# A convolution followed by token-major activations, GpSimd quantisation and a new instruction order

### What does this kernel compute?

```python
x = x + mlstm(layernorm(x), ctx, ctx)          # 8 heads of 32
h = layernorm(x)

def mlstm(q, k, v):
    ig, fg = gates(concat(q, k, v))            # per head
    log_D = tril(cs[:, None] - cs[None, :]) + ig;  D = exp(log_D - rowmax)
    C = (q_head @ k_head.T / sqrt(32)) * D
    n = max(abs(C.sum(-1)), exp(-rowmax))
    return norm_over_256(C / (n + 1e-6) @ v_head) * ln_scale

def act_quant(x):                              # one scale per token
    s = 127 / clip(max(abs(x), axis=-1), 1e-5)
    return clip(round(x * s), -128, 127) / s

def weight_quant(w):                           # one scale per matrix, values -1, 0, 1
    s = 1 / clip(mean(abs(w)), 1e-5)
    return clip(round(w * s), -1, 1) / s

h = act_quant(h) @ weight_quant(w1).T          # 256 -> 1024
h = silu(depthwise_conv3_over_tokens(h) + conv_b)
out = x + act_quant(h) @ weight_quant(w2).T    # 1024 -> 256
```

### What was edited?

Behind the convolution, each sequence's 128 tokens are transposed by TensorE, four chunks to a bank, so that the token is on the partition. ScalarE applies silu out of the bank into a buffer of four sequences (`tok`). The maximum is a reduction along memory, the scale is one number per partition, and GpSimd multiplies and adds the rounding constant in one instruction, per sequence. TensorE transposes back, ScalarE takes the constant off while it evicts to fp16, and the last product is done and stored per sequence. The hidden layer rotates through three banks in place of four. For chunks whose right tap is GpSimd's, ScalarE makes the product for the right tap first, the left tap gives the bank back, and GpSimd's addition follows. The weights' sums, their rounding and the norms ahead of the feed-forward part move to ScalarE; the two cuts of a weight matrix become one, and its transposes are fp32. The warm-up matmuls of the feed-forward part are removed, and all engines' orders are written out anew.

```diff
         qk_bank = [b_tr, b_dec, b_score[:, 0, :], b_score[:, 1, :]]
...
-        hid_bank = [b_hid[:, 0, :], b_hid[:, 1, :], b_score[:, 0, :], b_score[:, 1, :]]
+        hid_bank = [b_hid[:, 0, :], b_hid[:, 1, :], b_score[:, 0, :]]
+        tok_bank = [b_score[:, 1, :], b_dec[:]]
+        back_bank = [b_gate, b_tr]
+        out_bank = [b_cell[:, 0:D], b_cell[:, D:2 * D], b_cell[:, 0:D], b_cell[:, D:2 * D],
+                    b_cell[:, 0:D], hid_bank[0][:, 0:D], hid_bank[1][:, 0:D], hid_bank[2][:, 0:D]]
...
+        POOL_RIGHT = (1, 3, 5, 9, 11, 13)
+        DVE_RIGHT = [n for n in range(GROUPS * HC) if n not in POOL_RIGHT]
+        POOL_QUANT = (0, 1, 2, 3, 4, 5, 6, 7)
+        DVE_QUANT = ()
...
+            def hidden(n):
+                g, c = n // HC, n % HC
                 if c == 0:
...
+                    pe.wait_ge(w_ev, 4)
                     pe.wait_ge(xt_ready, SEQS * g + SEQS)
...
+                if n >= 3:
+                    pe.wait_ge(left_done, n - 2)
+                    if n - 3 in DVE_RIGHT:
+                        pe.wait_ge(right_done, DVE_RIGHT.index(n - 3) + 1)
...
+            def turn_hidden(q, i):
+                g, half = q // 2, q % 2
+                t = SEQS * q + i
+                if i == 0:
+                    pe.wait_ge(right_done, len([n for n in DVE_RIGHT if n < 4 * q + 4]))
+                    pe.wait_ge(right_added, len([n for n in POOL_RIGHT if n < 4 * q + 4]))
+                if t >= 2:
+                    pe.wait_ge(silu_done, t - 1)
+                elif t:
                     pe.wait_ge(decayed, 2 * B)
...
+                else:
+                    pe.wait_ge(cmat_ready, 2 * B)
+                for k in range(HC // 2):
+                    mm = pe.transpose(tok_bank[t % 2][:, k * P:(k + 1) * P],
+                                      hid[:, g, HC // 2 * half + k, i * S:(i + 1) * S], ident_f[:])
+                mm.then_inc(tok_psum, 1)
...
+            def turn_back(n, half):
+                if n in POOL_QUANT:
+                    pe.wait_ge(pool_quantised, POOL_QUANT.index(n) + 1)
+                else:
+                    pe.wait_ge(dve_quantised, DVE_QUANT.index(n) + 1)
+                if n:
+                    pe.wait_ge(hq_ready, 2 * n + half - 1)
+                else:
+                    pe.wait_ge(xt_ready, B)
+                    pe.wait_ge(w_ev, 8)
+                for k in range(HC // 2):
+                    c = HC // 2 * half + k
+                    mm = pe.transpose(back_bank[half][:, k * P:(k + 1) * P], tok[:, n % SEQS, c * P:(c + 1) * P],
+                                      ident_f[:])
+                mm.then_inc(back_psum, 1)
...
+            def ffn_out(n):
+                i = n % SEQS
+                pe.wait_ge(hq_ready, 2 * n + 2)
+                if n == 0:
                     pe.wait_ge(cell_step, 4 * B)
...
+                elif n in (2, 4):
+                    pe.wait_ge(result, n)
+                elif n > 4:
+                    pe.wait_ge(left_done, GROUPS * HC)
+                    pe.wait_ge(right_done, len(DVE_RIGHT))
+                for c in range(HC):
+                    mm = pe.matmul(out_bank[n], hq[:, c, i * S:(i + 1) * S], w2t[:, c, :],
+                                   start=c == 0 and n not in (1, 3), stop=c == HC - 1 and n not in (0, 2))
+                mm.then_inc(ffn_psum, 1)
...
+            turn_back(3, 0)
+            turn_hidden(2, 3)
+            turn_back(3, 1)
+            turn_hidden(3, 0)
+            ffn_out(1)
+            turn_hidden(3, 1)
+            turn_hidden(3, 2)
+            turn_hidden(3, 3)
+            ffn_out(2)
+            ffn_out(3)
+            turn_back(4, 0)
+            turn_back(4, 1)
+            turn_back(5, 0)
+            turn_back(5, 1)
+            ffn_out(4)
+            turn_back(6, 0)
+            turn_back(6, 1)
+            ffn_out(5)
+            turn_back(7, 0)
+            turn_back(7, 1)
+            ffn_out(6)
+            ffn_out(7)
...
+            def sum_weights(k):
+                act.wait_ge(w1_in if k == 0 else w2_in[k - 1], 16)
+                raw = w_raw[:, 0, :] if k == 0 else w_raw[:, 1, (k - 1) * HID:k * HID]
+                to = tok[:, 0:2, :].rearrange("p a n -> p (a n)") if k == 0 else tok[:, k + 1, :]
+                act.activation(to, raw, ACT.Abs, accum_out=w_abs[:, k:k + 1]).then_inc(w_sum, 1)
+            def round_weights(w):
+                act.wait_ge(w_factor, 1)
+                act.activation(w_raw[:, w, :], w_raw[:, w, :], ACT.Copy, bias=MAGIC,
+                               scale=w_scale[:, w:w + 1]).then_inc(w_rounded[w], 1)
...
+            def norm_mid(i):
+                act.wait_ge(rstd3, i // 2 + 1)
+                act.activation(xn[:, i, :], mid[:, i, :], ACT.Identity, bias=off3[:, i:i + 1],
+                               scale=rs3[:, i:i + 1]).then_inc(normed3, 1)
...
+            def silu(q, i):
+                half = q % 2
+                t = SEQS * q + i
+                act.wait_ge(tok_psum, t + 1)
+                if q == 2:
+                    act.wait_ge(back_psum, 2 * i + 2)
+                act.activation(tok[:, i, half * HID // 2:(half + 1) * HID // 2], tok_bank[t % 2],
+                               ACT.Silu).then_inc(silu_done, 1)
+            def round_back(n, half):
+                i = n % SEQS
+                act.wait_ge(back_psum, 2 * n + half + 1)
+                if n >= SEQS:
+                    act.wait_ge(ffn_psum, i + 1)
+                act.activation(hq[:, half * HC // 2:(half + 1) * HC // 2, i * S:(i + 1) * S],
+                               back_bank[half][:].rearrange("p (c s) -> p c s", c=HC // 2), ACT.Copy,
+                               bias=-MAGIC).then_inc(hq_ready, 1)
...
+            middle_tap(15)
+            silu(2, 0)
+            round_back(2, 0)
+            silu(2, 1)
+            round_back(2, 1)
+            silu(2, 2)
+            round_back(3, 0)
+            silu(2, 3)
+            silu(3, 0)
+            round_back(3, 1)
+            silu(3, 1)
+            silu(3, 2)
+            silu(3, 3)
+            round_back(4, 0)
+            round_back(4, 1)
+            round_back(5, 0)
+            round_back(5, 1)
+            round_back(6, 0)
+            round_back(6, 1)
+            round_back(7, 0)
+            round_back(7, 1)
...
+            def add_right(n):
+                k = POOL_RIGHT.index(n)
+                t = hid[:, n // HC, n % HC, :].rearrange("p (b s) -> p b s", b=SEQS)
+                r = right[:, k % 2, :].rearrange("p (b s) -> p b s", b=SEQS)
+                pool.wait_ge(right_ready, k + 1)
+                pool.wait_ge(left_done, n + 1)
                 pool.tensor_tensor(t[:, :, :S - 1], t[:, :, :S - 1], r[:, :, 1:], ALU.add).then_inc(right_added, 1)
...
+            def quantise(n):
+                pool.wait_ge(scale4, n // 2 + 1)
+                pool.tensor_scalar(tok[:, n % SEQS, :], tok[:, n % SEQS, :], q4[:, n:n + 1], MAGIC, ALU.mult,
+                                   ALU.add).then_inc(pool_quantised, 1)
...
+            add_right(9)
+            quantise(0)
+            quantise(1)
+            add_right(11)
+            quantise(2)
+            quantise(3)
+            add_right(13)
+            quantise(4)
+            quantise(5)
+            quantise(6)
+            quantise(7)
...
+            def cut_weights(w):
+                dve.wait_ge(w_rounded[w], 1)
+                dve.tensor_scalar(w_raw[:, w, :], w_raw[:, w, :], MAGIC - 1.0, MAGIC + 1.0, ALU.max,
+                                  ALU.min).then_inc(w_cut[w], 1)
...
+                if n in POOL_RIGHT:
+                    dve.wait_ge(right_ready, POOL_RIGHT.index(n) + 1)
...
+            def token_max(q, k):
+                g, half = q // 2, q % 2
+                dve.wait_ge(silu_done, SEQS * q + 2 * k + 2)
+                dve.tensor_reduce(mx4[:, g, 2 * k:2 * k + 2, half],
+                                  tok[:, 2 * k:2 * k + 2, half * HID // 2:(half + 1) * HID // 2], AX.X, ALU.max,
                                   apply_absolute_value=True).then_inc(absmax, 1)
...
+            def token_scale(g, k):
+                lo = SEQS * g + 2 * k
+                pair = slice(lo, lo + 2)
+                dve.wait_ge(absmax, 4 * g + 2 + k + 1)
+                step(dve.tensor_reduce(top4[:, pair], mx4[:, g, 2 * k:2 * k + 2, :], AX.X, ALU.max))
+                step(dve.tensor_scalar(deq4[:, pair], top4[:, pair], TINY, 1.0 / 127.0, ALU.max, ALU.mult))
+                dve.reciprocal(q4[:, pair], deq4[:, pair]).then_inc(scale4, 1)
+                dve_step.inc(dve.tensor_scalar(out4[:, pair], deq4[:, pair], w_mean[:, 1:2], None, ALU.mult))
...
+            token_max(2, 0)
+            token_max(2, 1)
+            finish(0)
+            finish(1)
+            token_max(3, 0)
+            token_scale(1, 0)
+            token_max(3, 1)
+            finish(2)
+            token_scale(1, 1)
+            finish(3)
+            finish(4)
+            finish(5)
```

(161 more changed lines are left out.)

725 lines of the change are left out of this document (283 added, 442 removed).

### What does the profiler show before the change?

How to read it: one execution, slowest core, us unless ns; L and a number is a source line. 1 busy time by engine, 2 the same in 40 slices (tenths; PEclk the granted TensorE clock), 3 DMA queues, 4 the chain that set the end, 5 groups by cost and what they waited for, 6 DMA issues and landing times.

```text
span 142.1 us, 1986 instructions; the slowest of 8 cores (139.5 to 142.1 us)
## 1 busy us (share of the span) xinstructions
PE 109.7 (77%) x651; PEld 78.6 (55%) x655; DVE 115.9 (82%) x248; ACT 84.4 (59%) x152; POOL 61.7 (43%) x89
## 2 busy tenths in 40 slices
PE   1649998968999899798989935597937449689390
PEld 1549996834764636466489402176523149578250
DVE  1158562997977999998999998979999999989922
ACT  1703349658773935494294378897758979418500
POOL 7520850150018386476737047306050799109200
PEclk9999999999999959999986999779999965999959
DMA  2999940000000000000000000000000000003104
GB/s 40 229 273 318 296 86 0 0 2 6 3 2 5 2 0 0 0 2 0 5 0 0 2 0 0 5 0 0 0 0 0 0 0 0 5 0 110 37 0 148
DMA packets 7225, 5.59 MB, mean 39 GB/s; under 512 B 2720, under 2 KB 6944, under 8 KB 7216
## 3 DMA queue, kind: packets, MB, share of 16 engines
q1 hardware_dynamic: 7040, 5.43, 13.4%
q10 hardware_dynamic: 176, 0.05, 0.4%
HBM read 4.39 MB, written 1.05 MB: 38 GB/s over the span
## 4 chain that ended last, share of the span: by engine, by line
DVE 47%; PE 21%; POOL 10%; ACT 7%; issue 6%; DMA 6%; DVEq 0%; SPq 0%; POOLq 0%; ACTq 0%
DVE hid L1249 11%; PE bank L378 6%; DMA ctx_rows<-in_ctx 6%; POOL rs L873 6%; DVE hid L1232 5%; PE bank L529 3%; DVE rows L1097 3%; DVE hid L1240 3%; DVE xn L1194 3%; PE score L448 2%; PE bank L460 2%; ACT hid L725 2%; DVE hid L1266 2%; ACT xn L708 2%; PE bank L365 2%
## 5 line engine op out<-in xcount | busy, mean ns | idle before, releaser
L872 POOL TENSOR_SCALAR ve<-mv 128x1 f32<-128x1 f32 (+2 forms) x14 | 4.2, 297 | 33.9 <-DVE mv L1157 22.9
L460 PEld LDWEIGHTS bank<-vals,cmat 128*128 128x128 f32 x128 | 15.4, 194 | 5.7 <-DVE hcell L1146 3.8
L448 PE MATMUL score<-q_heads,qk 128*128 128x512 f32 x32 | 17.4, 631 | 0.4 <-ACT q_heads L662 0.4
L1249 DVE TENSOR_REDUCE hid<-hid 128x512 f32<-128x2048 f32 (+1 forms) x6 | 17.4, 2904 | 0.1
L460 PE MATMUL bank<-vals,cmat 128*128 128x33 f32 x128 | 15.5, 277 | 2.3 <-DVE hcell L1146 1.3
L933 POOL TENSOR_TENSOR hid<-hid,q_rows 128x512 f32<-128x512 f32 x9 | 13.1, 1486 | 6.1 <-ACT q_rows L764 6.1
L928 POOL TENSOR_TENSOR hid<-hid,right 128x508 f32<-128x508 f32 x7 | 7.6, 1091 | 14.2 <-ACT right L733 14.2
L662 ACT ACTIVATE q_heads<-qk 32x256 f32<-32x256 f32 x32 | 13.2, 411 | 0.4
L341 PE MATMUL bank<-ident_f 128*128 128x128 f32 x64 | 10.2, 335 | 3.8 <-DVE hid L1249 3.8
L341 PEld LDWEIGHTS bank<-ident_f 128*128 128x128 f32 x64 | 10.2, 252 | 4.7 <-DVE hid L1249 4.3
L873 POOL TENSOR_TENSOR rs<-ve,half_neg 128x1 f32<-128x1 f32 (+2 forms) x14 | 12.1, 862 | 1.2
(11 more groups left out here) (148 smaller groups left out, 250.7 us busy)
## 6 DMA issues: line engine op xcount, KB each, us to landing
x_in<-in_x SPq DMA_DIRECT2D x2, 512.0 KB, 8.3
ctx_rows<-in_ctx SPq DMA_DIRECT2D x2, 512.0 KB, 9.2
hid<-in_w SPq DMA_DIRECT2D x1, 1024.0 KB, 14.1
hid<-in_w SPq DMA_DIRECT2D x2, 512.0 KB, 12.1
out<-mid SPq DMA_DIRECT2D x4, 256.0 KB, 2.2
keys<-part SPq DMA_DIRECT2D x18, 2.0 KB
ln_row<-in_ln_scale SPq DMA_DIRECT2D x1, 128.0 KB, 8.9
hid<-in_igate_w ACTq DMA_DIRECT2D x1, 24.0 KB
```

Source lines behind the costliest of these rows:

```text
L448: pe.matmul(b_score[:, c, :], qk[:, i, KC + c, :], q_heads[:, i % RING, c].rearrange("p r s -> p (r s)"), start=True, stop=True).then_inc( ...
L460: mm = pe.matmul(b_cell[:, CELL * h:CELL * (h + 1)], cmat[:, i % 2, h // HALF, h % HALF, :], vals[:, i, h, :], start=True, stop=True)
L1249: dve.tensor_reduce(hid[:, g, to, :], hid[:, g, first:slot(last) + 1, :].rearrange("p c n -> p n c"), AX.X, ALU.max, apply_absolute_value= ...
```

### What were the times without the change?

| what | before |
| --- | --- |
| time, median of 3 | 144.99 us (144.69 to 145.05) |
| profiled execution | 144.07 us, span 142.1 us |
| granted TensorE clock, mean of the slowest core | 0.927 |

### What was expected?

The prediction took the vector engine as the bound (115.9 us busy of 142.1). Savings of 4 to 5, 3 to 4 and 6 us gave about 131; 1 us added for waits made 132 us, range 127 to 139.

### Faster or slower?

Change in run time: -6.5%.

The changed kernel takes 135.06 us (median of 4, 134.56 to 136.56) where the kernel before takes 144.84 in the same comparison: a ratio of 0.9355, with an interval of 0.9268 to 0.9442. That is 9.8 us less, 3 us above the stated 132 and inside the range of 127 to 139. The three terms of the sum are another matter.

The account below looks back on a forecast made before the run.

Parts of the forecast that it names:

- The three terms of the sum: Savings forecast by stage: 4 to 5 us up to the first tap, 3 to 4 in the taps, 6 behind the last left tap.
- the prediction had 18: Behind the last left tap: about 18 us forecast in place of 23.9, 6 less.
- silu 5 and maximum and scale 2.2: Behind the last left tap: silu 5 us, as the token buffer holds the first group until turned back; maximum and scale 2.2.
- up to the first tap, 4 to 5 us less: Ahead of the first tap: some 10 us less vector work, of which in-order waits and a fuller TensorE leave 4 to 5.
- in the taps 3 to 4 us, because the scalar engine's 30.7 us stay: In the taps: some 12 us less vector work, but unchanged scalar engine time limits the saving to 3 to 4 us.
- The rival: Tail and taps: half-clock transposes and serialised banks and GpSimd queue bring back 10 and 5 us, about 147; slower given 0.04.

### Why the total was right and two of its terms were not

**The main cause: the vector engine paces the taps, and much of its work left them.** From the first to the last left tap the kernel went from 36.2 to 28.4 us. These 7.8 us are the largest part of the outcome; the tail gave 5.3 and the way to the first left tap took 4.0 back. In the kernel before the vector engine was busy for 34.7 of the 36.2, so nothing but less work for it could have shortened the stage by more than 1.5 us. In that stretch the token maxima took four reductions, 12.4 us, before (3.75, 3.75, 1.22 and 3.70 us, across chunks 512 elements apart), and 4 times 1.21 us after, along memory: 7.6 us less. The rows of the kernel before by shape, of which three and one fall into the stage:

```profile
L1249 DVE TENSOR_REDUCE hid<-hid 128x512 f32<-128x2048 f32 x4 | 15.0, 3743 | 0.0
...
L1249 DVE TENSOR_REDUCE hid<-hid 128x512 f32<-128x1024 f32 x2 | 2.4, 1224 | 0.1
```

With the four new ones computed twice, the stage became 5.2 us longer and the whole kernel took 140.1 us, 5.0 more, for 4.8 us of added work. So a us of vector work there is about a us of the kernel. That the new layout is what took 7.6 us out is read from the two traces; no run put the old maxima back.

**That gain needs the early return of the banks.** With GpSimd's additions again ahead of the left taps, the changed kernel took 139.9 us, 4.9 more: the stage was 34.6 us long and the vector engine waited 10.1 us of it for GpSimd. So 6.2 of the stage's 7.8 us would be lost without this part. It is no gain by itself: the kernel before, with four banks, had the additions ahead of the left taps too, and its vector engine waited for none of them in the taps (its longest wait there is 0.7 us, for the scalar engine).

**The second cause: the tail.** Behind the last left tap the time went from 23.9 to 18.6 us; the prediction had 18. Its first terms, silu 5 and maximum and scale 2.2, measured 7.0 together. The two quantisations were put at 3 us, from copies of 256 elements, and measured 2.2; what follows them was put at 8 us and measured 9.4. The tail before held a maximum over a whole group, its transposes, a scale spread over the partitions and the product of all four sequences at once; now the sequences follow each other. It also held work at half clock: its last sixteen product matmuls took 3.50 us with the granted clock at 0.72 and then 0.50, sixteen others of the same form 1.91 us at full clock. The mean granted clock of the tail was 0.86 and is 1.00. No run undid the tail's layout alone, so its share is read from the traces.

**The step that failed: "up to the first tap, 4 to 5 us less".** The first left tap came at 86.0 us in place of 82.0, 4 us later (4.3 as a mean of the cores). The prediction took the vector engine as the limit of the cell (45.2 us busy of 50) and passed over the same table's 45.6 of 50 for TensorE, and it did not ask where the moved work would stand in the other queues. So 8 to 9 us were missed, and they fall into two halves.
- The cell starts late: its first product comes at 36.8 us for 32.6. In the new order the scalar engine spreads four sequences' heads ahead of the gates' log-sigmoid (26.2 us for 23.7), the vector engine spreads parts ahead of the floor's logarithm, and TensorE then waits 3.9 us for the floor's exponential. With the old order put back there, the first product came 4.1 us earlier as a mean of the cores, the first tap 3.2 and the end 2.6. The time, which is that of the slowest core, was 134.1 us and can't be told from 135.1. So the late start is most of the 4.3 us by which the first tap came late, and only part of that shows in the metric.
- The relief came, and was given back inside the cell. With the weights' sums, one rounding and the norms put back on the vector engine, the changed kernel took 139.0 us, 3.9 more, and needed 53.1 us from the first product to the first tap in place of 49.2 (its granted clock from 66 to 72 us was 0.57 for 1.00, so the clock may have a part in it). But the kernel before needed 49.4. While TensorE sets the pace, a sequence takes 4.71 us (4.29 with the two matmuls left out that add its causal mask). From the fifth sequence's first exponential to the last of all it takes 21.1 us, and 21.7 in the kernel before; leaving out those matmuls, 3.4 us in all, made that part no shorter (21.7) and left the whole at 134.8 us. In that part the scalar engine waits 2.1 us for the weights' mean and rounds for twice 2 us, with exponentials queued behind.

Which link of the second half of the cell is the decisive one, the roundings on the scalar engine, the chain of norms through GpSimd, the scalar and the vector engine, or stretches of TensorE at a lower clock, stays open: no run moved the roundings alone. The turning of the second weight matrix is hardly it. Put behind the input transposes again, it left the first tap at 86.0 us and made the taps 4.0 us longer (138.4 us, 3.3 more), so moving it forward was one of the gains.

**The step that was mis-sized: "in the taps 3 to 4 us, because the scalar engine's 30.7 us stay".** It measured 7.8 us. The vector engine had 9.1 us less to do there, for 12 forecast, but the scalar engine's time did not stay: between the first and the last left tap it fell from 29.0 to 25.6 us. Fifteen silu instructions became ten (2.9 us less) and the second weight matrix's copies left (2.0 us), more than the five roundings of transposed banks (2.9 us) and two norms (1.1 us) that came in. Both engines are now busy for 25.6 of 28.4 us, and neither has room: 4.8 us more on the vector engine cost 5.0, and 2.4 us more on the scalar engine, with 2.2 us on TensorE, cost 3.3.

**The rival came in small.** The feared 147 us, from half clock under 128 added fp32 transposes without warm-up matmuls, did not come: the granted clock of the taps' stage rose from 0.90 to 0.98 and that of the tail from 0.86 to 1.00. But half clock stands at the beginning of the taps on the slowest core, 0.50 from 84 to 86 us and 0.65 from 86 to 88, and the length of the stage goes with it: it took 27.3 us on the four cores that were granted 1.00 in it, 28.3 and 28.4 on the two at 0.98, 29.2 and 29.3 on the two at 0.95 and 0.96. No run changed the clock alone.

**How the errors met.** Ahead of the taps the forecast was 8.5 us too good (4 us lost for 4 to 5 gained), in the taps about 4 us too bad, and in the tail 0.7 us too good (5.3 us gained for 6); 1 us had been added for waits of the new order. That leaves some 4 us too good by the marks of one core's trace, and 3 us by the times: the total was near because two errors largely cancelled, which is luck, and not because each stage was understood.

### What carries over to other kernels?

Relief of the busiest engine is worth something only in the stages that it paces, so split the span at the events that hand one stage to the next and ask the question in each. Work moved to another engine's in-order queue should be checked for what stands behind it: an order that let the cell's first product come 4.2 us later took back what the relief was to bring, and a cell with 10 us of idle vector time was no shorter. Read the marks on all cores before a run is called without effect: the old order ahead of the cell moved the slowest core by 1 us and the mean core by 2.3. Where buffers rotate, let the last reader give the buffer back, and put an addition that no longer reads it behind that point.

### What did the runs show of the hardware?

- What a reduction costs depends on the layout: a maximum of 2048 elements in four pieces 512 apart took 3.74 us (1.83 ns for one), a sum of 2048 in memory order 2.27 us (1.11 ns), a maximum of 1024 in memory order 1.21 us (1.18 ns), and one of 1024 in two pieces 1.22 us.
- GpSimd multiplied and added with one input tensor in 1.12 us for 1024 elements (1.09 ns for one), and added two tensors in 1.09 us for 508 (2.14 ns). The Trainium skill's GPSIMD Engine Reference, section "Engine selection", has two-input operations about 2 times slower than on the vector engine and one-input ones at roughly line rate. This case agrees with the first: in the kernel before, the product of two 128x512 tensors took 0.69 us on the vector engine and 1.28 on GpSimd (medians), 1.85 times as long. It agrees with the step between the two as well.
- A TensorE that is shown as busy for 40.6 of 42.0 us set the period of the sequences (4.71 us, 4.29 without two matmuls) in the first half of that stretch; in the second half taking matmuls away made nothing shorter. The period, not the busy share, told it.
- A gap on TensorE was followed by a lower clock. In the changed kernel it had nothing to do from 30.0 to 33.9 us; its granted clock was 0.50 from 34 to 38 us, the level of 1.2 GHz, and 128x512 bf16 matmuls started 0.43 us apart, against 0.21 to 0.22 from 42 us on, at full clock. In the kernel before, where it did 10.6 us of work between 30 and 42 us, the clock stayed at 1.00. With the old order put back, the slowest core had the low clock as well, 0.50 from 34 to 36 us, while three others were granted 1.00 throughout the cell. From the timeline of the changed kernel:

```profile
35.02 0.63 PE L416 MATMUL bank<-rows,seq_of 128*128 128x512 bf16 x1
35.45 0.63 PE L425 MATMUL bank<-rows,keys 128*128 128x512 bf16 x1
...
42.45 0.38 PE L416 MATMUL hidden<-rows,seq_of 128*128 128x512 bf16 x1
42.66 0.38 PE L425 MATMUL hidden<-rows,keys 128*128 128x512 bf16 x1
```
